# One test of all the integer weights in place of seven, in a four-layer kernel on one Trainium2 core

## The chip, the core and the metric

The kernel runs on one core of a Trainium2 chip (trn2). The metric is the time of one execution on the device in microseconds (us). The engines are TensorE (PE; PEld is its weight load), VectorE (DVE), ScalarE (ACT), GpSimd (POOL) and SyncE (SP, whose queue issues the DMAs here). They run at the same time and wait for each other through semaphores.

## What is computed

x has 1024 tokens of 512 floats. Four layers follow each other, each as x = x + layernorm(layer(layernorm(x))): linear attention with 8 key/value heads (a first memory M and z, of which only the output is used), a gated feed forward with integer weights, sliding-window attention, and a last matmul with 2-bit weights. The change touches the first two. The feed forward is

```
gate_w = gate_t.astype(f32) * gate_s[:, None]      # gate_t, up_t: (1792, 512) integers in -1..1
up_w   = up_t.astype(f32) * up_s[:, None]
down_w = down_t.astype(f32) * down_s[:, None]      # down_t: (512, 1792)
hidden = silu(x @ gate_w.T) * (x @ up_w.T)
out    = hidden @ down_w.T
```

## The kernel before

**Products.** Matrices are split into a high part (fp32r, rounded) and a low part (what is left), and a product is three matmuls: high by high, low by high, high by low (`product`, lines 1172 to 1174). For integer weights the high part is exact as long as the integers are small, the low part is all zeros, and the third matmul can go.

**Feed forward.** Its 1792 inner columns are 14 slices of 128, taken in 7 pairs. One slice is a 128x1536 tile of integers (gate, up and down weights), loaded by SP into one of two buffers `f_raw` (`load_slice`, line 330). POOL makes the high part, `f_hi`, one pair ahead (`split_slice`, `split_pair`), DVE the low part in three pieces (`slice_lo`, line 926), and there are two sets of each, for even and odd pairs. TensorE makes gate and up products of both slices (lines 1277, 1278) over the 1024 tokens in two halves, ACT silu and the high part of hidden, DVE hidden and its low part, and TensorE multiplies by the down weights, tile by tile of 128 tokens (lines 1283, 1284); DVE adds the results to acc (line 976).

**The test.** For every pair ACT squares the low parts of its two slices and sums them per partition (`square_lows`, line 675, 128x3072), TensorE sums over partitions by a matmul with ones (`sum_squares`, line 1269, in the middle of the down products of the pair before), and DVE copies the sum out of PSUM (`flag`, line 936). TensorE's sequencer then loads that value and branches (`either`): the branch for zero has two matmuls per product, the other one three. Pair 0 stands alone, pairs 1 to 4 are a loop over two pairs, 5 and 6 stand alone, and each has both branches.

**Linear attention** comes before it, 8 heads. For each, SP loads `a_raw` (320 KB) and `wo_raw` (1 MB) into one of two buffers. POOL splits and adds them (`prepare_head`: a_hi, a_lo, wo_pair, wo_sum, wos_hi, wos_lo, lines 456 to 477) when TensorE has done the projection of the head before. TensorE projects both halves of the tokens, multiplies M by the output weights of the next head (`m_times_wo`, which waits for wos_lo), and makes denominators (line 1232) and outputs. ACT makes exp, relu and sq_hi of each half, and mw_hi, the high part of M times Wo, which DVE needs at the start of the next head. DVE makes sq and sq_lo of each half, the denominators, eight additions to acc (line 869), and mw_lo. The heads from 2 on are loops over pairs of heads on every engine, so their waits are against registers. In these loops `wait_apart` puts a semaphore operation behind such a wait.

**Where feed forward and attention meet.** SP loads slices 0 and 1 at the start, before the heads; POOL splits them between the heads' preparations 3 and 4; DVE makes three pieces of their low parts at the start of head 6 and three at the start of head 7; ACT squares them behind head 7. Slices 2 and 3 are loaded as soon as the pieces are made. SP's queue is in order: a DMA whose wait isn't met holds up all behind it.

Of the kernel before, what the change touches and what calls it, by code (L numbers as in the profile page):

```python
# [5 lines left out]
F32 = mybir.dt.float32  # L6
F32R = mybir.dt.float32r
I32 = mybir.dt.int32
# [3 lines left out]
P = 128  # L12
# [23 lines left out]
DEN_STEP = 48  # L36


def build(nc, x_in, a_w, a_wo, a_z, a_bq, f_w, f_scale, down_s, l_qkv, l_wo, d_q, d_zp, d_scale, d_bias,
          rope, rope_turned, mask, ident_in, out):  # L40
    with ExitStack() as ctx:
# [24 lines left out]
        lo_squares = sb(ctx, "lo_squares", [P, 1])  # L66
        inexact = sb(ctx, "inexact", [1, 2])
# [25 lines left out]
        with ExitStack() as part:  # L93
# [7 lines left out]
            squares = sb(part, "squares", [P, 2, F_W])  # L101
            sb(part, "behind_linear_attention", [P, A_FLOATS - 5 * T - 2 * T - 6 * F_W - HID])
# [120 lines left out]
        squares_set = sem("squares_set")  # L223
        squares_summed = sem("squares_summed")
        inexact_set = sem("inexact_set")
# [80 lines left out]
        def _(sync):  # L306
# [27 lines left out]
            for s in range(2):  # L334
                load_slice(s, s)
# [19 lines left out]
            with sync.Fori(1, FT // 2) as i:  # L355
                for s in range(2):
                    sync.wait_ge(f_lo_set, 6 * i + 3 * s - 3)
                    load_slice(2 * i + s, s)
# [33 lines left out]
        def _(pool):  # L392
# [56 lines left out]
            def prepare_head(h, s, first):  # L449

                wait_apart(pool, a_loaded[s], 16 * (h // 2 + 1) if first else 16 * h[1])
                hh = h if first else h[0]
                if not first:
                    wait_apart(pool, mw_done, hh - 1)
                    wait_apart(pool, a_proj, 2 * hh - 2)
                nc.gpsimd.tensor_scalar(a_hi[:, s, :], a_raw[:, s, :], 1.0, 1.0, ALU.mult, ALU.mult)\
                    .then_inc(a_hi_set, 1)
                pool.wait_ge(a_hi_set, hh + 1)
                nc.gpsimd.tensor_tensor(a_lo[:, s, :], a_raw[:, s, :], a_hi[:, s, :].bitcast(F32), ALU.subtract)\
                    .then_inc(a_lo_set, 1)  # L460
                if first and h == 0:
                    for step in range(3, STEPS):
                        norm_step(0, step)
                pool.wait_ge(wo_loaded[s], 16 * (h // 2 + 1) if first else 16 * h[1])
                if not (first and h == 0):
                    pool.wait_ge(wo_summed, hh)
                nc.gpsimd.tensor_tensor(wo_pair[:], wo_raw[:, s, 0:2, :], wo_raw[:, s, 2:4, :], ALU.add)\
                    .then_inc(wo_pairs, 1)
                pool.wait_ge(wo_pairs, hh + 1)
                if not (first and h == 0):  # L470
                    pool.wait_ge(wos_lo_set, hh)
                nc.gpsimd.tensor_tensor(wo_sum[:], wo_pair[:, 0, :], wo_pair[:, 1, :], ALU.add).then_inc(wo_summed, 1)
                wait_apart(pool, wo_summed, hh + 1)
                nc.gpsimd.tensor_scalar(wos_hi[:, s, :], wo_sum[:], 1.0, 1.0, ALU.mult, ALU.mult)\
                    .then_inc(wos_hi_set, 1)
                pool.wait_ge(wos_hi_set, hh + 1)
# [5 lines left out]
            prepare_head(0, 0, True)  # L482
# [5 lines left out]
            prepare_head(1, 1, True)  # L488

            def split_slice(f, s, odd, loads, used):  # L490
                pool.wait_ge(f_loaded[s], 16 * loads)
                if used is not None:
                    wait_apart(pool, f_down, used)
# [5 lines left out]
            for s in range(2):  # L499
                split_slice(s, s, 0, 1, None)  # L500
            with pool.Fori(2, KV // 2) as i:
                for s in range(2):
                    prepare_head((2 * i + s, i + 1), s, False)
# [7 lines left out]
            pool.wait_ge(squares_set, 1)  # L511
            norm(1)

            for s in range(2):
                split_slice(2 + s, s, 1, 2, None)
            clear_acc(1)

            def split_pair(p, odd, used):
                for s in range(2):
# [1064 lines left out]
```

## Time and profile before

| | us |
|---|---|
| three runs | 1108.82, 1110.93, 1111.33 (median 1110.93) |
| span of the profiled execution | 1107.1 |
| time of that execution as a whole | not recorded; the median is 3.8 above the span |
| linear attention, with its norm | 0 to 160 |
| feed forward, to its norm | 160 to 335 |
| the rest | 335 to 1107 |
| TensorE busy, share of the span | 89% |
| mean granted TensorE clock | 0.970 |

The span goes from the first to the last instruction. A matmul of 128x512 is drawn 0.39 us long, but one starts every 0.23 us, since they are pipelined: TensorE's pace is read from the starts. "Issue" in the chain of waits is time in which an engine waited for nothing that the profile shows.

### The profile page before, as it was taken

The page shows a single profiled execution, that of the slowest core. Times are in us where ns is not written, and L with a number is a line of the kernel's source. Part 1 is how long each engine was busy: PE and PEld are TensorE (multiplying, and loading weights), DVE is VectorE, ACT ScalarE, POOL GpSimd, SP SyncE. Part 2 cuts the span into 40 slices and gives each one's busy share as a digit, 9 for nine tenths or more (in the row PEclk, how much of TensorE's full clock was granted, in tenths as well). Part 3 has the DMA queues.
Part 4 walks back from the last instruction along what each step waited for, and adds up shares of the span by engine and source line. Part 5 has one row for each costly group of instructions (what it writes and reads, how often), then busy time and mean ns, then how long its engine had stood idle before and what let it go on. Part 6 is the DMA issues. An engine that isn't in the chain of part 4 may idle for free.

```text
span 1107.1 us, 18196 instructions
## 1 busy us (share of the span) xinstructions
PE 986.6 (89%) x5894; PEld 861.1 (78%) x5894; DVE 805.6 (73%) x1785; ACT 414.1 (37%) x1025; POOL 451.7 (41%) x633
## 2 busy tenths in 40 slices
PE   5899958999993889999998999999899999999876
PEld 4677736777773788888887888888788898888755
DVE  5767886656659867777775877777677777777676
ACT  5133354333324333333332333334233433333553
POOL 6965163111106643433433333433343343475452
PEclk9999969999996999999999999999999999999898
DMA  9410101111103001011011011011010010011002
GB/s 349 152 64 36 58 1 58 58 58 57 67 1 144 11 1 58 1 39 59 1 40 60 1 39 58 1 38 59 2 39 18 41 39 1 30 55 33 1 1 76
DMA packets 12046, 52.71 MB, mean 48 GB/s; under 512 B 1712, under 2 KB 2096, under 8 KB 8880
## 3 DMA queue, kind: packets, MB, share of 16 engines
q1 hardware_dynamic: 11952, 51.47, 13.0%
q8 instruction: 57, 0.93, 0.3%
q14 instruction: 37, 0.30, 0.1%
HBM read 49.37 MB, written 2.10 MB: 46 GB/s over the span
## 4 chain that ended last, share of the span: by engine, by line
PE 67%; DVE 18%; issue 8%; POOL 4%; ACT 2%; DMA 0%; DVEq 0%; ACTq 0%; SPq 0%; POOLq 0%
PE bank L1172 16%; PE bank L1174 16%; PE bank L1173 15%; PE bank L1277 5%; PE bank L1278 5%; DVE q_by_sin L1026 3%; PE bank L1440 2%; PE bank L1400 2%; PE bank L1283 2%; PE bank L1284 2%; DVE pT_lo L1030 2%; DVE q_by_cos L1021 2%; DVE stats L796 2%; DVE stats L811 1%; DVE xn_lo L832 1%
## 5 line engine op out<-in xcount | busy, mean ns | idle before, releaser
L598 POOL TENSOR_SCALAR probs<-probs,row_inv 128x128 f32<-128x128 f32 (+1 forms) x256 | 104.9, 433 | 140.0 <-DVE row_inv L1145 140.0
L557 POOL TENSOR_TENSOR qT<-q_by_cos,q_by_sin 128x512 f32<-128x512 f32 x64 | 82.5, 1290 | 194.8 <-DVE q_by_sin L1026 194.8
L736 ACT ACTIVATE probs<-probs,neg_max 128x128 f32<-128x128 f32 (+1 forms) x256 | 113.6, 445 | 97.5 <-DVE neg_max L1055 97.5
L1021 DVE TENSOR_TENSOR q_by_cos<-bank,cos_sin_T 128x512 f32<-128x512 f32 x64 | 44.2, 691 | 108.7 <-PE bank L1174 107.2
L1400 PE MATMUL bank<-ident,probs 128*128 128x128 f32 x384 | 60.8, 284 | 34.8 <-DVE pT_lo L1030 27.1
L1026 DVE TENSOR_TENSOR q_by_sin<-bank,cos_sin_T 64x512 f32<-64x512 f32 x128 | 88.2, 689 | 4.0
L722 ACT ACTIVATE pT_hi<-bank 128x512 fp32r<-128x512 f32 x96 | 57.2, 597 | 71.2 <-PE bank L1400 71.2
L1172 PE MATMUL bank<-xn_hi,qkv_odd_hi 128*128 128x256 f32 x256 | 74.7, 292 | 5.9 <-issue 5.9
L1047 DVE CUSTOM_DVE_ANT_0 probs<-bank,masks 128x128 f32<-128x128 f32 (+1 forms) x256 | 78.0, 351 | 1.5 <-PE bank L1440 0.5
L728 ACT ACTIVATE oT_hi<-bank 128x512 fp32r<-128x512 f32 x64 | 37.6, 588 | 109.7 <-PE bank L1174 109.6
L1400 PEld LDWEIGHTS bank<-ident,probs 128*128 128x128 f32 x384 | 44.4, 144 | 43.0 <-DVE pT_lo L1030 34.6
L1172 PE MATMUL bank<-xn_hi,qkv_even_hi 128*128 128x256 f32 x256 | 74.1, 290 | 0.5 <-DVE q_by_sin L1026 0.5
L1030 DVE TENSOR_TENSOR pT_lo<-bank,pT_hi 128x512 fp32r<-128x512 f32 x96 | 65.4, 683 | 12.4 <-ACT pT_hi L722 10.6
L1173 PE MATMUL bank<-xn_lo,qkv_odd_hi 128*128 128x256 f32 x256 | 72.8, 284 | 0.0
L1174 PE MATMUL bank<-xn_hi,qkv_odd_lo 128*128 128x256 f32 x256 | 72.8, 284 | 0.0
L1174 PE MATMUL bank<-xn_hi,qkv_even_lo 128*128 128x256 f32 x256 | 72.6, 284 | 0.0
L1173 PE MATMUL bank<-xn_lo,qkv_even_hi 128*128 128x256 f32 x256 | 72.6, 284 | 0.0
L1035 DVE TENSOR_TENSOR oT_lo<-bank,oT_hi 128x512 fp32r<-128x512 f32 x64 | 43.9, 685 | 30.8 <-ACT oT_hi L728 30.8
L1191 PE MATMUL bank<-ident,acc 128*128 128x128 f32 x128 | 24.4, 347 | 43.9 <-ACT acc L630 38.8
L1277 PE MATMUL bank<-xn_hi,f_even_hi 128*128 128x512 f32 x128 | 53.2, 416 | 6.3 <-issue 3.2
L743 ACT ACTIVATE kT_hi<-bank 128x256 fp32r<-128x256 f32 x32 | 12.2, 383 | 121.6 <-PE bank L1384 121.6
L1191 PEld LDWEIGHTS bank<-ident,acc 128*128 128x128 f32 x128 | 19.4, 180 | 49.0 <-ACT acc L630 40.5
(182 smaller groups left out, 3308.5 us busy)
## 6 DMA issues: line engine op xcount, KB each, us to landing
f_raw<-f_w SPq DMA_DIRECT2D x14, 768.0 KB, 4.4
wo_raw<-a_wo SPq DMA_DIRECT2D x8, 1024.0 KB, 4.8
qkv_even_raw<-l_qkv SPq DMA_DIRECT2D x4, 1536.0 KB, 7.5
qkv_odd_raw<-l_qkv SPq DMA_DIRECT2D x4, 1536.0 KB, 6.7
lwo_even_raw<-l_wo SPq DMA_DIRECT2D x4, 1024.0 KB, 4.8
lwo_odd_raw<-l_wo SPq DMA_DIRECT2D x4, 1024.0 KB, 4.8
a_raw<-a_w SPq DMA_DIRECT2D x8, 320.0 KB, 3.1
x<-x_in SPq DMA_DIRECT2D x8, 256.0 KB, 4.5
```

What stands on the lines that cost most here:

```text
L557: nc.gpsimd.tensor_tensor(qT[:, b % 2, :, 2 * j:2 * j + 2, :].rearrange("p t h c -> p h t c"), q_by_cos[:].rearrange("p (h t c) -> p h t c ...
L598: nc.gpsimd.tensor_scalar(probs[:, c], probs[:, c], row_inv[:, j:j + 1], 1.0, ALU.mult, ALU.mult).then_inc(probs_set, 1)
L736: nc.scalar.activation(probs[:, c], probs[:, c], ACT.Exp, bias=neg_max[:, j:j + 1], scale=SCALE, accum_out=row_sum[:, j:j + 1]).then_inc(e ...
L1021: nc.vector.tensor_tensor(by_cos, q, cos_sin_T[:, 0, None, :].to_broadcast([P, G // 2, 2 * P]), ALU.mult).then_inc(q_cos, 1)
L1026: nc.vector.tensor_tensor(by_sin[to], q[source], tab, ALU.mult).then_inc(done, 1)
L1030: nc.vector.tensor_tensor(pT_lo[:, j, :], bank[2 + (j + 1) % 2][:, :], pT_hi[:, j, :].bitcast(F32), ALU.subtract).then_inc(pT_lo_set, 1)
L1047: nc.vector.tensor_tensor_reduce(out=probs[:, c], in0=bank[sbank][:, sc], in1=m, scale=1.0, scalar=LOWEST, op0=ALU.add, op1=ALU.max, accum ...
L1172: nc.tensor.matmul(o, lhs[0], rhs[0], start=start, stop=False)
L1173: nc.tensor.matmul(o, lhs[0], rhs[1], start=False, stop=False)
L1174: return nc.tensor.matmul(o, lhs[1], rhs[0], start=False, stop=stop)
L1277: nc.tensor.matmul(o, lhs[0], rhs[0], start=start, stop=False)
L1400: last = nc.tensor.transpose(bank[2 + (j + 1) % 2][:, h * P:(h + 1) * P], probs[:, o:o + P], ident[:])
```

## The change

The low parts are no longer tested. All 14 slices are loaded once during linear attention, for the test alone, and ACT sums the squares of the integers themselves: two slices behind each of the heads 0 to 6, into one column of `weight_squares` per slice. If the sum over all is not above 2^22, no integer is over 2^11, and all high parts are exact. One matmul, a reduction over 14 numbers and a comparison make one flag, and one branch chooses between two full versions of the seven pairs. The slices are tested in the order 2 to 13, 0, 1, so that `f_raw` holds slices 0 and 1 at the end; POOL splits them behind the last head's preparation, and DVE makes all six pieces of their low parts at the start of head 7. A load of a tested slice waits until the square of the slice two before it is made. The loops over heads and over pairs are written out on all engines, with constants in the waits. SP's order from head 2 on is: a_raw and wo_raw of head h, then slices 2h-2 and 2h-1 of the test's order. In the version for exact weights TensorE waits for POOL's high parts alone.

```diff
@@ sync @@
+            def check_slice(i):
+                if i >= 2:
+                    sync.wait_ge(weights_squared, i - 1)
+                load_slice(CHECK_ORDER[i], i % 2)
...
-            with sync.Fori(1, KV // 2) as i:
-                for s in range(2):
-                    sync.wait_ge(a_lo_set, 2 * i + s - 1)
-                    load_a(2 * i + s, s)
-                    sync.wait_ge(wo_pairs, 2 * i + s - 1)
-                    load_wo(2 * i + s, s)
...
+            for h in range(2, KV):
+                sync.wait_ge(a_lo_set, h - 1)
+                load_a(h, h % 2)
+                sync.wait_ge(wo_pairs, h - 1)
+                load_wo(h, h % 2)
+                for i in (2 * h - 2, 2 * h - 1):
+                    check_slice(i)
+            for f in range(2, FT):
+                sync.wait_ge(f_lo_set, 3 * (f - 1))
+                load_slice(f, f % 2)
@@ gpsimd @@
-            for s in range(2):
-                prepare_head((2 + s, 2), s, False)
-            for s in range(2):
-                split_slice(s, s, 0, 1, None)
-            with pool.Fori(2, KV // 2) as i:
-                for s in range(2):
-                    prepare_head((2 * i + s, i + 1), s, False)
+            for h in range(2, KV):
+                prepare_head(h, h % 2)
+            for f in range(2):
+                split_slice(f)
...
-            pool.wait_ge(squares_set, 1)
             norm(1)
@@ scalar @@
-                nc.scalar.activation(not_read, f_lo[odd][:, :, :].bitcast(F32), ACT.Square,
-                                     accum_out=lo_squares[:]).then_inc(squares_set, 1)
...
+            def square_weights(i):
+
+                act.wait_ge(f_loaded[i % 2], 16 * (i // 2 + 1))
+                if i:
+                    act.wait_ge(weights_squared, i)
+                nc.scalar.activation(qkv_even_hi[:, 0:F_W], f_raw[:, i % 2, :], ACT.Square,
+                                     accum_out=weight_squares[:, i:i + 1]).then_inc(weights_squared, 1)
+
+            for h in range(KV):
+                head(h, h % 2, h == 0)
+                if h < KV - 1:
+                    for i in (2 * h, 2 * h + 1):
+                        square_weights(i)
@@ vector @@
-            def flag(p, odd):
-                dve.wait_ge(squares_summed, p + 1)
-                nc.vector.tensor_scalar(inexact[:, odd:odd + 1], bank[0][0:1, 0:1], 1.0, None, ALU.mult)\
+            def flag():
+
+                dve.wait_ge(squares_summed, 1)
+                nc.vector.tensor_reduce(out=square_sum[:], in_=bank[0][0:1, 0:FT], axis=mybir.AxisListType.X,
+                                        op=ALU.add).then_inc(squares_added, 1)
+                dve.wait_ge(squares_added, 1)
+                nc.vector.tensor_scalar(inexact[:], square_sum[:], EXACT_SQUARE, None, ALU.is_gt)\
                     .then_inc(inexact_set, 1)
...
-            head(KV - 2, 0, False, False, (0, 1, 2))
-            head(KV - 1, 1, False, True, (3, 4, 5))
+            for h in range(KV):
+                head(h, h % 2, h == 0, h == KV - 1, range(6) if h == KV - 1 else ())
@@ tensor @@
+            def sum_squares():
+
+                pe.wait_ge(weights_squared, FT)
+                nc.tensor.matmul(bank[0][0:1, 0:FT], ones[:], weight_squares[:], start=True, stop=True)\
                     .then_inc(squares_summed, 1)
...
             def pair(exact, p, odd, first, last):
+                pe.wait_ge(f_hi_set if exact else f_lo_set, 2 * (p + 1) if exact else 6 * (p + 1))
...
-                    if t == TILES - 4 and not last:
-                        pe.wait_ge(silu_set, 4 * p + 4)
-                        sum_squares(p + 1)
-
-            def either(p, odd, first, last):
-                wait_apart(pe, f_lo_set, 6 * (p + 1))
-                wait_apart(pe, inexact_set, p + 1)
-                low = pe.value_load(inexact[0:1, odd:odd + 1].bitcast(I32))
-                with pe.If(low == 0):
-                    pair(True, p, odd, first, last)
-                with pe.Else():
-                    pair(False, p, odd, first, last)
+
+            def pairs(exact):
+                for p in range(FT // 2):
+                    pair(exact, p, p % 2, p == 0, p == FT // 2 - 1)
...
+            pe.wait_ge(inexact_set, 1)
+            low = pe.value_load(inexact[0:1, 0:1].bitcast(I32))
+            with pe.If(low == 0):
+                pairs(True)
+            with pe.Else():
+                pairs(False)
```

## Rows read from the trace of the kernel before

**Rows 1.** The page, parts 1 and 2: span, busy time of each engine.

```profile
span 1107.1 us, 18196 instructions
...
PE 986.6 (89%) x5894; PEld 861.1 (78%) x5894; DVE 805.6 (73%) x1785; ACT 414.1 (37%) x1025; POOL 451.7 (41%) x633
```

**Rows 2.** Chain of waits, 186 to 313 us: start, us, what.

```profile
188.43 0.12 PE bank L1269 x2
188.55 0.43 PE bank L1283
...
191.55 1.68 issue
193.24 0.49 PE bank L1277
193.73 0.23 PE bank L1278
...
265.11 0.36 PE bank L1277
```

**Rows 3.** Who waited for whom, 160-340 us: total us, times, longest.

```profile
PE bank L1277 <- issue: 6.4, 4, 1.7
```

**Rows 4.** By stretch: length, PE, PEld, DVE, ACT, POOL busy, clock, DMA.

```profile
193.24:312.06 118.82, 114.06 (x491) 89.86 (x491) 77.23 (x119) 40.19 (x50) 13.77 (x9) 1.00 0.16 56
```

**Rows 5.** DMA queues at 191-193.5, 194.5-216, 287-289 us: packets, MB, share.

```profile
q8 instruction: 1, 0.02, 3.1%
...
q8 instruction: 1, 0.02, 0.3%
...
DMA packets 0, 0.00 MB, mean 0 GB/s; under 512 B 0, under 2 KB 0, under 8 KB 0
```

**Rows 6.** Engines in order of time, before pair 5: start, length, engine, instruction.

```profile
286.79 0.14 DVE L936 TENSOR_SCALAR inexact<-bank 1x1 f32<-1x1 f32 x1
...
287.77 0.39 PE L1277 MATMUL bank<-xn_hi,f_odd_hi 128*128 128x512 f32 x1
```

**Rows 7.** ACT in order of time, heads 3, 7; idle before in brackets.

```profile
73.32 0.69 ACT L655 ACTIVATE expq<-bank,bq 128x512 f32<-128x512 f32 x1 [8.32 <-PE bank L1174]
...
136.58 0.63 ACT L664 ACTIVATE sq_hi<-sq 128x512 fp32r<-128x512 f32 x1 [0.76 <-DVE sq L881]
137.12 2.75 ACT L675 ACTIVATE qkv_even_hi<-f_even_lo 128x3072 fp32r<-128x3072 f32 x1
```

**Rows 8.** The page, part 6: DMA issues, KB each, us to landing.

```profile
f_raw<-f_w SPq DMA_DIRECT2D x14, 768.0 KB, 4.4
wo_raw<-a_wo SPq DMA_DIRECT2D x8, 1024.0 KB, 4.8
...
a_raw<-a_w SPq DMA_DIRECT2D x8, 320.0 KB, 3.1
```

**Rows 9.** All engines in order of time, heads 3 and 4.

```profile
77.18 0.49 PE L1172 MATMUL bank<-mw_hi,sq_hi 128*128 128x512 f32 x1 [0.16 <-DVE sq_lo L887]
...
78.42 2.84 POOL L467 TENSOR_TENSOR wo_pair<-wo_raw 128x1024 f32<-128x1024 f32 x1
...
80.26 1.56 DVE L887 TENSOR_TENSOR sq_lo<-sq,sq_hi 128x512 fp32r<-128x512 f32 x1
...
83.86 1.30 POOL L477 TENSOR_TENSOR wos_lo<-wo_sum,wos_hi 128x512 fp32r<-128x512 f32 x1
...
90.43 0.39 PE L1172 MATMUL bank<-wos_hi,a_hi 128*128 128x512 f32 x1
```

**Rows 10.** DVE in order of time, start of head 7.

```profile
130.10 1.88 DVE L931 TENSOR_TENSOR f_even_lo<-f_raw,f_even_hi 128x512 fp32r<-128x512 int32 x3
...
133.23 0.69 DVE L881 SCALAR_TENSOR_TENSOR sq<-expq,reluq 128x512 f32<-128x512 f32 x1 [1.24 <-ACT reluq L657]
```

**Rows 11.** Chain of waits, from the projection's end in head 7.

```profile
131.50 0.02 issue
...
131.93 0.69 ACT expq L655
```

More of the change, by code:

```diff
@@ L448, in _, with prepare_head @@
             pool.wait_ge(consts_set, 3)
[L449 to L455, printed above, removed]
+            def prepare_head(h, s):
+                pool.wait_ge(a_loaded[s], 16 * (h // 2 + 1))
+                if h >= 2:
+                    pool.wait_ge(mw_done, h - 1)
+                    pool.wait_ge(a_proj, 2 * h - 2)
@@ L463, in prepare_head @@
                         norm_step(0, step)
-                pool.wait_ge(wo_loaded[s], 16 * (h // 2 + 1) if first else 16 * h[1])
-                if not (first and h == 0):
-                    pool.wait_ge(wo_summed, hh)
+                pool.wait_ge(wo_loaded[s], 16 * (h // 2 + 1))
+                if h:
+                    pool.wait_ge(wo_summed, h)
                 nc.gpsimd.tensor_tensor(wo_pair[:], wo_raw[:, s, 0:2, :], wo_raw[:, s, 2:4, :], ALU.add)\
                     .then_inc(wo_pairs, 1)
-                pool.wait_ge(wo_pairs, hh + 1)
@@ L481, in _ @@
                 norm_step(0, step)
-            prepare_head(0, 0, True)
+            prepare_head(0, 0)
             for h in range(KV):
@@ L664, in head @@
                     nc.scalar.activation(sq_hi[:, c], sq[:, c], ACT.Copy).then_inc(sq_hi_set, 1)
-            head(0, 0, True)
-            head(1, 1, False)
-            def square_lows(p, odd, first):
-                act.wait_ge(f_lo_set, 6 * (p + 1))
-                if not first:
-                    act.wait_ge(squares_summed, p)
-                not_read = qkv_even_hi[:].rearrange("p (s n) -> p s n", s=2) if first else squares[:]
-                nc.scalar.activation(not_read, f_lo[odd][:, :, :].bitcast(F32), ACT.Square,
-                                     accum_out=lo_squares[:]).then_inc(squares_set, 1)
-            with act.Fori(1, KV // 2) as i:
-                for s in range(2):
-                    head(2 * i + s, s, False)
-            square_lows(0, 0, True)
+            def square_weights(i):
[9 more added lines that the diff above has]
+                        square_weights(i)
             norm(1)
@@ L921, in head @@
                 if last:
-                    flag(0, 0)
+                    flag()
                     norm_step(1, 2)
@@ L977, in pair @@
                         .then_inc(f_acc, 1)
-                    if t == TILES - 3 and not last:
-                        flag(p + 1, 1 - odd)
                     if last and t % 2 == 1:
@@ L998, in _ @@
                 qkv_low(0, 0, k)
-            with dve.Fori(0, (PAIRS - 3) // 2) as i:
-                pair(2 * i + 1, 1, False, False)
-                pair(2 * i + 2, 0, False, False)
-            pair(PAIRS - 2, 1, False, False)
-            pair(PAIRS - 1, 0, False, True)
+            for p in range(1, PAIRS):
+                pair(p, p % 2, False, p == PAIRS - 1)
             for s in range(CHUNKS - 1, STEPS - 1):
```

101 lines of the change are left out of this document (34 added, 67 removed).

## The prediction, made before the changed kernel ran

> **What bounds the kernel now.** I read the page first. The span is 1107.1 us and TensorE is busy for 89% of it [rows 1], so the question is where TensorE stands still around the change. The stages follow from the program's order in time: linear attention runs to about 150 us, the feed forward from 160 to 335 us, and sliding attention and the last layer take the rest. The diff touches the first two alone.
>
> The next view is the chain of waits through the feed forward. It is TensorE from end to end: matmuls at 0.23 us each, with nothing of DVE, ACT or POOL in it between 171 and 327 us, except at the seams between pairs. There are six seams (pairs 0 to 6). At four of them the chain holds 1.54 to 1.68 us of "issue", in which TensorE waits for nothing that the profile shows, and the matmul behind it costs 0.49 instead of 0.23. At the seam before pair 4 there is only a first matmul of 0.36, and before pair 5 nothing [rows 2]. In the middle of each pair's down projection stand two passes of the squares' matmul (0.12), and the matmul behind them takes 0.43 [rows 2]. The waits of TensorE in this stretch, grouped, give the stalls together: 6.4 us, four times, 1.7 the longest [rows 3].
>
> Why four seams and not six? The queue of instruction loads tells: one packet lands inside the stall before pair 1 (so too before pairs 2, 3 and 6), and none moves around the seam before pair 5 [rows 5]. There the same flag, value load and branch were done: the flag was written at 286.79 and the next pair's first matmul began at 287.77, directly behind the last one [rows 6]. So the test itself fits into 0.98 us under the last matmuls; the 1.6 us stall is the fetch of code that a jump over the other branch needs.
>
> What a rule says against this: the Trainium skill ("Advanced Engine Details and Errata", Control Flow Timing) prices a branch at about 51 ns and a compare-and-branch at about 108 ns. By these alone six seams would hold under 1 us, and the change would give some 3 us with the squares' matmuls. The trace disagrees at four seams of six. The Trainium skill has the missing part on another page ("Runtime: NRT & Kernel Launch", Instruction fetch mechanics): fetching ahead is sequential, and a taken branch out of the fetched window waits for a DMA. With that rule the trace agrees: the packets of rows 5 lie in the stalls.
>
> **The change, part by part.**
>
> Feed forward, removed. (a) The four stalls: 6.4 us [rows 3] (in the chain 1.68 + 1.64 + 1.59 + 1.54 = 6.45). (b) The restart after each: 0.49 - 0.23 = 0.26, four times, and 0.36 - 0.23 = 0.13 at pair 4: 1.2 us. (c) Six of the seven squares' matmuls (the first stays, outside the pairs): 0.12 + 0.43 - 0.23 = 0.32 each, 1.9 us. Sum 9.5 us. A check from another side: pairs 1 to 5 last 118.82 us from first matmul to first matmul [rows 4]; five times 96 matmuls at 0.2333 are 112.0, so 6.8 is lost there, and the seam before pair 1 with pair 0's squares adds 1.94 + 0.32: 9.1 us. I take 9.3. All of it lies on the path.
>
> Does something else come late once TensorE no longer pauses? The splits of POOL wait for the end of a pair, one pair ahead of use. In pairs 1 to 5 DVE is busy 77.23 of 118.82 us, ACT 40.19 and POOL 13.77 [rows 4]; over 112 us they still have room, and the squares leave ACT besides. A pair's weights land 4.4 us after their issue [rows 8], and the issue follows DVE's subtractions, a good 9 us ahead of the pair's end. Nothing.
>
> The code now runs straight through seven pairs of about 230 TensorE instructions. One jump is left, over the unused branch, behind pair 6; TensorE waits for the norm there from 327 to 354 us anyway. The branch into pair 0 lies under TensorE's 1.67 us wait for xn_lo, as it does now. Both nothing.
>
> Linear attention, added on ACT: 14 squares over 128x1536 int32. Not shown; the nearest row is the square over 128x3072 f32, 2.75 us, with a short read of the sum behind it [rows 7]. Bounds for one: half of it, 1.4, and all of it, 2.75 (were int32 twice as slow). Through the 128x512 copy at 0.63 [rows 7] it is 0.63 + 1024 x 0.83 ns = 1.5, and I take 1.6 with the accumulator. Two per head are 3.2 us, 5.9 at the upper bound. They stand behind sq_hi; ACT does mw_hi there and then idles 8.3 us until TensorE's next projection ends [rows 7]. DVE reads mw_hi only behind its eight additions to acc, some 6 us later. So a cover of 8.3 us hides 3.2, and 5.9 at the worst: zero. Were it gone, the next Exp would be late, then sq, and TensorE's output products would wait. Square follows the Copy without a table load [rows 7].
>
> SP's queue: the slices stand in front of the heads' loads, so load 5 of a_raw goes out behind squares 4 and 5, that is at 64.5 (where ACT ends sq_hi of head 2) + 3.2 = 67.7 or so, with slices 6 and 7 (65.9 and 67.5) just before it. Served one behind the other, 65.9 + 4.4 + 4.4 + 3.1 gives 77.8 for a_raw, and 4.8 more, 82.6, for wo_raw [rows 8]. POOL takes up wo_raw at 78.42, so it might be up to 4.2 us late; its wos_lo ends at 85.16 now, and TensorE reads it at 90.43, 5.3 us later [rows 9]. Zero again, and the same distances hold in heads 4, 6 and 7. But 4.2 of 5.3 is not far off, and a rival below starts here.
>
> DVE: three of the six subtractions of slices 0 and 1 move from head 6 to head 7, 3 x 0.63 = 1.9 us, in front of its first sq. DVE idles 1.24 us there now [rows 10], and sq is on the chain: +0.64 us, and the rest of head 7 and the norm hang on DVE. At best the delay is zero, at worst 1.9. In head 6 they leave an idle stretch: nothing. The flag becomes a reduction over 1x14 and a comparison instead of one operation of 0.14 [rows 6], on DVE's chain before the norm: one more and a wait, +0.2 (0.13 to 0.4).
>
> POOL: its splits of slices 0 and 1 move from 54.2 to about 116-119, beside DVE's work of head 6: between zero and 0.9 (sq_lo takes 1.56 beside POOL's work [rows 9], where operations of its size take 0.69 without it [rows 10]); I take zero, as TensorE has slack in that head.
>
> Unrolled heads: ACT's Exp begins 0.43 us after the projection ends, behind register work [rows 11]. With constants that goes; TensorE waits for it only in head 3, 0.16 us idle plus 0.26 of restart [rows 9]: -0.4. In head 7 the six subtractions cover it.
>
> Sum: -9.3 + 0.64 + 0.2 - 0.4 = -8.9 us, 1098.2 us of span. The profiled execution has only its span on record; the median of the three runs is 1110.93, 3.8 above it, and I keep that difference: **1102.0 us**.
>
> **The rivals.**
> (1) The unrolled heads give more. If 0.5 us of register work were on the path in all six looped heads: 3 us more, 1099. Against: TensorE's projection of the other half covers it in five of six. Chance 0.10.
> (2) The stalls stay in part, as straight code must be fetched too, some 230 instructions per pair. If each of six page changes cost 1.5 us, the time would be 1102 + 9 = 1111, no change; if half of them, 1106.5. Against: packets of the same queue also land in the middle of pairs (between 194.5 and 216 us, for one [rows 5]), where TensorE never pauses. Chance 0.10, half of it for no change. The branch prices of the Trainium skill (above), taken alone, would leave a gain of 3 us and 1108; the stalls of rows 3 are the evidence against them, and I give that no more than a part of this chance.
> (3) Slower: the loads of a head, queued behind two slices that wait for ACT's squares, come too late for POOL. It costs from the point where POOL is over 5.3 us late in heads 4 to 7 [rows 9], and turns the result from 7.6 us late (four times 2.3 is 9), that is where wo_raw needs 17.7 us from issue to landing; at 9 us late it is 4 x 3.7 = 15 us, 1117. For: one queue, 2.9 MB at once. Against: 4.8 us for wo_raw, and 16.7 us for the four loads one behind the other [rows 8]. Chance 0.03.
> (4) The change picks the wrong branch. The squares' sum is some 1.8 million (14 x 128 x 1536 weights, two thirds of them +-1), under 2^22 = 4.2 million, so the flag is 0. If not, 48 more matmuls per pair: 7 x 48 x 0.2333 = 78 us, 1180. Chance 0.01.
>
> **How the numbers follow.** The forecast has 0.76. Its own bounds: -0.6 to +1.3 for the subtractions, +0.2 for the flag, +0.9 for POOL beside DVE, 0.2 for the two ways to the first term, and the spread of the runs shown (1108.82 to 1111.33), 1.3 either way: 1099.5 to 1105.5. Rival 1 and the better half of rival 2 widen it to 1098.0 to 1106.5. Within 0.2% means within 2.2 us, about what a measurement of this kernel can tell from no change. Faster: 0.76 + 0.10 + 0.05 and a bit of the rest, 0.92; same 0.04; slower 0.04.
>
> **What would show it.** Right: no issue of over 0.3 us and no instruction packet with TensorE idle between 171 and 325 us, pairs of 22.4 us, the first norm 0 to 1 us later, and two ACT squares of about 1.5 us in each idle stretch of heads 0 to 6. Wrong: a wait of TensorE for wos_lo in heads 4 to 7; 0.49 us matmuls inside the pairs; or a time over 1106.5.

## The result: 1.7% faster, two fifths of it from a loop the change does not touch

| | before | after |
|---|---|---|
| runs (us) | 1108.82 to 1111.33 (4) | 1090.32, 1090.60, 1091.46, 1093.50 |
| median | 1110.95 | 1091.03 |
| profiled execution: span | 1107.1 | 1091.6 |
| mean granted clock | 0.970 | 0.968 |

The ratio is 0.983 (0.981 to 0.985): 19.9 us less, where 8.9 were forecast. The time lies 7 us below the range. In a later sitting it was 1089.63 against 1108.50, again 0.983. The profiled execution of after is the slowest of its four (1093.5, 1.9 above its span), and that of before, by the same distance, the fastest of its; so the spans differ by 15.5 only.

Sliding attention runs through 32 slots, and in nearly every one TensorE makes a group of eight score products (L1440, now L1404). On every engine slots 5 to 28 are a loop of three passes over eight slots, so the loop jumps back twice. The stages of both kernels, between starts of the same instructions: TensorE's first gate product, the second pair's first, the first transpose of the norm behind the feed forward, the second and the thirtieth group of score products, and the end ("after, again" is experiment 11, "all straight" experiment 10):

```
us             start  pair 0  pairs 1-6+norm  to slots  28 slots  tail
before         160.0   33.2       152.8         53.6      603.5   103.9
after          159.5   32.0       145.2         53.6      595.6   105.8
after, again   160.3   29.3       145.1         52.3      595.2   102.9
all straight   160.0   30.8       145.2         53.7      591.9   102.7
```

The feed forward gives 1.3 + 7.6 = 8.9 us (33.24 + 152.80 against 31.98 + 145.15). Sliding attention, whose code is the same, gives 7.9. That is what I had missed. The last stage is 1.9 us longer in this trace of after, and 1.0 shorter in the second one.

The page of after, parts 1, 3 and 6 [rows 1, 8]:

```profile
span 1091.6 us, 17699 instructions
...
PE 981.9 (90%) x5882; PEld 860.1 (79%) x5882; DVE 804.8 (74%) x1780; ACT 416.3 (38%) x1039; POOL 450.7 (41%) x633
...
HBM read 58.81 MB, written 2.10 MB: 56 GB/s over the span
...
f_raw<-f_w SPq DMA_DIRECT2D x26, 768.0 KB, 4.3
wo_raw<-a_wo SPq DMA_DIRECT2D x8, 1024.0 KB, 9.0
...
a_raw<-a_w SPq DMA_DIRECT2D x8, 320.0 KB, 7.0
```

Both loads of a head now take about twice as long to land, being queued behind two slices; no wait in linear attention is longer for it (wos_lo holds TensorE once for 0.3 us, as before). By stretch, pairs 1 to 5 [rows 4]:

```profile
191.51:303.05 111.54, 111.54 (x482) 90.03 (x481) 77.69 (x114) 26.09 (x40) 15.30 (x10) 1.00 0.18 59
```

118.82 us have become 111.54, and TensorE is busy in all of them. The chain of waits at the seam before pair 1 [rows 2]:

```profile
191.43 0.24 PE bank L1255
191.67 0.23 PE bank L1248
```

Neither issue nor a slow first matmul. Now the unforeseen part. The kernel of before, TensorE in order of time, where the loop over the slots of sliding attention jumps back for the first time (idle before an instruction in brackets):

```profile
601.23 0.36 PE L1172 MATMUL bank<-xn_hi,qkv_odd_hi 128*128 128x256 f32 x1 [0.41 <-issue]
601.42 0.28 PE L1173 MATMUL bank<-xn_lo,qkv_odd_hi 128*128 128x256 f32 x1
601.54 0.28 PE L1174 MATMUL bank<-xn_hi,qkv_odd_lo 128*128 128x256 f32 x1
604.02 0.39 PE L1172 MATMUL bank<-xn_hi,qkv_odd_hi 128*128 128x256 f32 x1 [2.20 <-issue]
...
605.33 0.41 PE L1174 MATMUL bank<-xn_hi,qkv_odd_lo 128*128 128x256 f32 x1
605.55 0.41 PE L1172 MATMUL bank<-xn_hi,qkv_odd_hi 128*128 128x256 f32 x1
```

The same place in the kernel after:

```profile
591.90 0.36 PE L1148 MATMUL bank<-xn_hi,qkv_odd_hi 128*128 128x256 f32 x1 [0.43 <-issue]
592.10 0.28 PE L1149 MATMUL bank<-xn_lo,qkv_odd_hi 128*128 128x256 f32 x1
592.21 0.28 PE L1150 MATMUL bank<-xn_hi,qkv_odd_lo 128*128 128x256 f32 x1
592.33 0.28 PE L1148 MATMUL bank<-xn_hi,qkv_odd_hi 128*128 128x256 f32 x1
```

Before, three matmuls run, then TensorE stands 2.20 us, and soon afterwards matmuls start every 0.21 us instead of every 0.12. By stretch, with the granted clock third from the right, before:

```profile
604.00:610.00 6.00, 5.98 (x38) 5.98 (x39) 1.61 (x3) 1.07 (x3) 0.00 (x0) 0.72 0.01 4
779.00:785.00 6.00, 5.89 (x38) 5.89 (x39) 1.67 (x3) 1.07 (x3) 0.00 (x0) 0.73 0.01 3
```

and after, in the six microseconds behind the same jump:

```profile
592.00:598.00 6.00, 6.00 (x52) 6.00 (x53) 3.09 (x6) 1.67 (x4) 3.21 (x8) 1.00 0.03 7
```

The price of a jump shows in the distance of the score groups around it (the third in each list is the first behind the jump, in after the second). Before:

```profile
569.30 1.05 PE L1440 MATMUL bank<-kT,qT 128*128 128x128 f32 x8
590.59 1.05 PE L1440 MATMUL bank<-kT,qT 128*128 128x128 f32 x8
616.44 1.05 PE L1440 MATMUL bank<-kT,qT 128*128 128x128 f32 x8
```

After:

```profile
581.25 1.05 PE L1404 MATMUL bank<-kT,qT 128*128 128x128 f32 x8
603.16 1.05 PE L1404 MATMUL bank<-kT,qT 128*128 128x128 f32 x8
```

A slot takes 21.3 us; the one with the jump took 25.85 and takes 21.91, and the one with the second jump 26.36 against 22.10: 8.2 us in two jumps (the other 26 slots are 0.3 longer together). 5.1 of the 8.2 are less issue (5.9 against 0.8 us), and the other 3.1 go with the lower clock behind it.

The theory for the experiments: TensorE's code comes in blocks (an instruction packet is 0.02 MB [rows 5]), and what a jump costs depends on where its target lies in a block. The Trainium skill ("Runtime: NRT & Kernel Launch", Instruction fetch mechanics) has blocks of 256 instructions, fetched one after the other, and a wait where a jump leaves the part fetched. By my count of the compiled program's instructions the loop's top was 9 ahead of a block's end before (about the three matmuls and their waits that ran before the stall); the change puts 1123 instructions more in front of it, and the top is now 166 ahead. These places are counted, not measured, and experiments 3 and 4 show that the count is off by some instructions. The rival: something else in the change (waits written with constants, the missing test) makes sliding attention faster.

### The profile page after: what moved, and what is told of

Same layout as the page of the kernel before. It is cut to its first block, busy times and chain, and to the rows that moved or that the text cites. A ratio compares the mean times of both kernels' runs of the same rounds, so it can differ in the third digit from the quotient of the medians.

```text
span 1091.6 us, 17699 instructions
## 1 busy us (share of the span) xinstructions
PE 981.9 (90%) x5882; PEld 860.1 (79%) x5882; DVE 804.8 (74%) x1780; ACT 416.3 (38%) x1039; POOL 450.7 (41%) x633
## 4 chain that ended last, share of the span: by engine, by line
PE 66%; DVE 20%; issue 8%; POOL 4%; ACT 1%; DVEq 0%; DMA 0%; ACTq 0%; POOLq 0%
PE bank L1148 16%; PE bank L1150 15%; PE bank L1149 15%; PE bank L1248 5%; PE bank L1249 5%; DVE q_by_sin L1002 3%; PE bank L1404 3%; PE bank L1364 2%; PE bank L1254 2%; PE bank L1255 2%; DVE pT_lo L1006 2%; DVE q_by_cos L997 2%; DVE stats L778 2%; DVE stats L793 1%; DVE xn_lo L814 1%
## 5 line engine op out<-in xcount | busy, mean ns | idle before, releaser
L718 ACT ACTIVATE probs<-probs,neg_max 128x128 f32<-128x128 f32 (+1 forms) x256 | 113.5, 445 | 97.5 <-DVE neg_max L1031 97.5
```

What stands on the lines that cost most here:

```text
L718: nc.scalar.activation(probs[:, c], probs[:, c], ACT.Exp, bias=neg_max[:, j:j + 1], scale=SCALE, accum_out=row_sum[:, j:j + 1]).then_inc(e ...
```

## The experiments

Each is given with its own runs of before on the same chip; "two jumps" are the slots with the first and second jump back of sliding attention's loop.

**1. The kernel of before, its later code shifted.** 50 matmuls that never run stand in the unused branch of the last pair.

```diff
                 with pe.Else():
                     pair(False, p, odd, first, last)
+                    for _ in range(50 if last else 0):
+                        nc.tensor.matmul(bank[0][:, :], f_hi[odd][:, 0, 0:P], xn_hi[:, 0, 0:HALF], ...)
```

> The kernel before, with 50 matmuls (100 instructions) more at the end of the last pair's branch for inexact weights, which never runs. Nothing that runs is changed; only all of TensorE's code behind it lies 100 instructions further on. Theory (place of the code): in the kernel before, the top of the sliding attention's loop lies some 9 instructions ahead of the end of a 256-instruction block of instruction loads, as three matmuls run after each jump back and then 2.20 and 2.39 us are lost; moved by 100, it lies as in the changed kernel. Expected: both stalls go, the periods with a jump back fall from 25.85 and 26.37 us to about 22, and the time falls by 7 to 9 us, to 1102 to 1104. The feed forward stays as it is (four stalls). Rival (the feed forward's or the linear attention's change brings the loss down the line, or it was luck of single runs): the time stays within 1 us of the kernel before and the stalls of 2.2 us are there.

1102.45 us against 1110.39, ratio 0.993 (0.991 to 0.996). Nothing that is executed has changed. The waits of TensorE in 400 to 1000 us, in the kernel of before (who waits for what: us in all, times, longest):

```profile
PE bank L1172 <- issue: 5.9, 4, 2.4
```

and here:

```profile
PE bank L1172 <- issue: 1.4, 2, 0.7
```

Two jumps: 22.06 and 22.16 us; the feed forward keeps its stalls (6.1 us of issue). All as expected: 8 us hang on the place of the code alone (5 to 10 by the interval; 28 slots take 595.7 us instead of 603.5).

**2. The changed kernel, shifted back to the bad place.** The same 79 times in its unused branch.

> The changed kernel, with 79 matmuls (158 instructions) more at the end of the branch for inexact weights, which never runs. Theory (place of the code): the loop's top comes to lie 8 instructions ahead of a block's end, three matmuls run and then TensorE stands for about 2.2 us at each of the two jumps back, its granted clock falls behind that, and the time rises by 7 to 9 us to 1098 to 1100. Rival: code that never runs costs nothing, the time is that of the changed kernel, 1090 to 1093.

1097.62 us (1096.49 to 1098.31), ratio 0.988 (0.985 to 0.991). Two jumps: 26.1 and 27.4. TensorE at the first:

```profile
592.99 0.55 PE L1148 MATMUL bank<-xn_hi,qkv_odd_hi 128*128 128x256 f32 x1 [3.25 <-issue]
593.34 0.41 PE L1149 MATMUL bank<-xn_lo,qkv_odd_hi 128*128 128x256 f32 x1
```

The changed kernel loses 6.6 us against its first runs (1091.03), 8.0 against its second (1089.63); 1098 to 1100 were expected. The rival falls. Not as expected is the stall's form: it stands ahead of the first matmul, in one piece of 3.25 and 3.52 us, and not behind the third.

**3. The same with 71**, so that the top is counted 24 instructions ahead of a block's end.

> The changed kernel, with 71 matmuls that never run, so that the sliding attention's loop starts 24 instructions ahead of its block's end and not 8. Theory (the next block is fetched when the one before it is entered): some ten matmuls run behind the jump, 1.2 us, and then TensorE stands for 1.0 to 1.6 us in place of 2.2 or more; the time is between the changed kernel and the one moved by 158, 1094 to 1098. Rival (only whether a block's end is near at all decides): the same 2.2 to 3.5 us and 1097.6.

1094.97 us, ratio 0.988 (0.985 to 0.991); two jumps: 25.7 and 25.8.

```profile
589.38 0.28 PE L1148 MATMUL bank<-xn_hi,qkv_odd_hi 128*128 128x256 f32 x1
591.53 0.36 PE L1149 MATMUL bank<-xn_lo,qkv_odd_hi 128*128 128x256 f32 x1 [1.87 <-issue]
591.70 0.42 PE L1150 MATMUL bank<-xn_hi,qkv_odd_lo 128*128 128x256 f32 x1
```

The stall moves with the place: at both jumps seven matmuls run before it, and it lasts 1.87 and 1.68 us. Expected were some ten matmuls and 1.0 to 1.6 us, so neither the theory's numbers nor the rival's (2.2 us or more) were met; the time was. My count of where a block ends is off by some five instructions.

**4. The feed forward's half alone.** The kernel of before with TensorE's seven pairs in one branch, tested by pair 0's squares only (the squares and flags of pairs 1 to 6 are left out), filled up so that the slot loop's top stays where it was.

```diff
-            either(0, 0, True, False)
-            with pe.Fori(0, (FT // 2 - 3) // 2) as i:
...
+            with pe.If(low == 0):
+                pairs(True)
+            with pe.Else():
+                pairs(False)
+                for _ in range(73):
+                    nc.tensor.matmul(...)
```

> The kernel before, with its feed forward's seven pairs written out in one branch on TensorE alone, decided by pair 0's low parts; the test of pairs 1 to 6 is left out (ACT's squares, TensorE's matmuls, DVE's flags). Heads, loads and the other engines' loops stay. Matmuls that never run bring the sliding attention's loop to the same place in its block as in the kernel before (246 of 256, 247 before). My sum's terms alone: -9.3 us (8.8 if the difference of the two traces is the better measure), so 1101.5 to 1102.5, with the sliding attention's two stalls of 2.2 us still there. Rival (place of the code is not what counts): the stalls of the sliding attention go here too, and the time is 1092 to 1095.

1099.30 us (1098.65 to 1103.64) against 1110.39, ratio 0.990 (0.987 to 0.993): 11 us by the medians, 2 more than expected, but 7.9 in the trace's feed forward, with no issue there. The slots keep their stalls (26.3 and 27.1):

```profile
PE bank L1167 <- issue: 4.8, 2, 2.4
PE bank L1166 <- issue: 1.3, 2, 0.8
```

One matmul runs behind the first jump before the stall here, three in the kernel of before and in experiment 5, though my count puts all three loops within one instruction of each other: the count does not tell to the instruction where the stall comes. With experiment 1 the medians of the two halves make 7.9 + 11.1 = 19.0 us, of the change's 19.9; the interval of the second alone reaches from 8 to 15 us, so that they meet so closely is luck. By the traces' stages the halves are 7.8 and 7.9.

**5. Short jumps.** The kernel of before, its unused branches reduced to one matmul (117 in the last, to keep the place of the slot loop). Tests and flags stay.

```diff
                 with pe.Else():
-                    pair(False, p, odd, first, last)
+                    for _ in range(117 if last else 1):
+                        nc.tensor.matmul(...)
```

> The kernel before with its seven tests, flags, value loads and branches as they are, but with a single matmul in each branch for inexact weights (that branch's computation is left out; it never runs), and matmuls that never run behind the last one, so that the sliding attention's loop keeps its place in its block (246 of 256). Now the jump at the end of a pair goes 3 instructions on and not 200 to 330. Theory (the seams' stalls are the fetch of code behind a long jump): TensorE's four stalls of 1.54 to 1.68 us and their slow first matmuls go, 6.4 + 1.0 us, the squares' matmuls stay, the sliding attention's stalls of 2.2 us stay: 1102 to 1104, pairs 1 to 5 last 113.5 to 114 us in place of 118.82. Rival (the stall is the flag, the value load and the branch themselves): the seams keep 1.5 us or more, and the time is within 1.5 us of the kernel before.

1101.51 us against 1108.45, ratio 0.993 (0.990 to 0.995). No issue between 170 and 325 us, and pairs 1 to 5 in 114.38 us instead of 118.82 (113.5 to 114 expected). So value load, test and branch fit under the last matmuls, and the 6.4 us of [rows 3] are the price of jumping over 200 to 330 instructions.

The slot loop keeps its stalls (5.5 us of issue, 2.1 the longest), but the two jumps take 25.2 and 24.4 us, not 25.85 and 26.36: 28 slots are 2.7 us shorter than in before. Six microseconds behind each stall:

```profile
599.00:605.00 6.00, 5.79 (x37) 5.78 (x37) 2.12 (x4) 1.07 (x3) 0.00 (x0) 0.72 0.02 4
773.00:779.00 6.00, 5.93 (x51) 5.93 (x51) 3.18 (x5) 1.67 (x4) 0.97 (x1) 1.00 0.01 4
```

Behind the second of two equal stalls (2.12 and 2.11 us) the clock stayed at full, and that jump is the cheapest of the ten with a stall of 1.7 us or more (two each in before and in experiments 2 to 5). So the lower clock is a price of its own, which comes behind most of these stalls but not behind all. By the medians the change is 6.9 us here, by the stages 6.4 in the feed forward and 2.7 in the slots, with 1.8 lost between them.

**6. Every square twice** (changed kernel; ACT does 28 of them).

```diff
+                nc.scalar.activation(qkv_even_hi[:, F_W:2 * F_W], f_raw[:, i % 2, :], ACT.Square,
+                                     accum_out=again_squares[:, i:i + 1])
```

> The changed kernel with every one of ACT's 14 squares made twice (the second sum is not used), 3.2 us more work of ACT in each of the heads 0 to 6. ACT still idles 4.46 us there in the changed kernel. Theory (my zero for the squares): no change, within 1 us of 1091, and 1.2 us or so of idle time are left. Rival (the squares delay something else, mw_hi or the loads that wait for them): each head gets later, 1 us or more per head, 1096 or more.

1093.15 us (1091.24 to 1097.40) against 1108.45, ratio 0.987 (0.984 to 0.990). That is 2 us above the changed kernel's first median, where at most 1 was expected, and far from the 1096 of the rival; the interval touches the changed kernel's own (0.981 to 0.985), so the times neither show nor exclude a loss of 1 to 3 us. The trace shows more. ACT behind head 2 in the changed kernel:

```profile
63.86 1.47 ACT L667 ACTIVATE qkv_even_hi<-f_raw 128x1536 fp32r<-128x1536 int32 x1
65.24 0.18 ACT L667 ACTIVATION_READ_ACCUMULATOR qkv_even_hi<-f_raw 128x1 f32 x1
65.51 1.49 ACT L667 ACTIVATE qkv_even_hi<-f_raw 128x1536 fp32r<-128x1536 int32 x1
66.90 0.19 ACT L667 ACTIVATION_READ_ACCUMULATOR qkv_even_hi<-f_raw 128x1 f32 x1
67.00 0.58 ACT L642 ACTIVATE mw_hi<-bank 128x512 fp32r<-128x512 f32 x1
72.04 0.69 ACT L651 ACTIVATE expq<-bank,bq 128x512 f32<-128x512 f32 x1 [4.46 <-PE bank L1150]
```

and DVE at the start of head 7 with the squares twice:

```profile
130.17 0.69 DVE L845 TENSOR_TENSOR mw_lo<-bank,mw_hi 128x512 fp32r<-128x512 f32 x1 [0.97 <-ACT mw_hi L643]
130.78 3.69 DVE L916 TENSOR_TENSOR f_even_lo<-f_raw,f_even_hi 128x512 fp32r<-128x512 int32 x6
```

The four heads from 51 to 112 us take 60.8 us instead of 60.3, and in head 7 mw_lo now waits for mw_hi, and all behind it up to the norm is 1.0 us late (21.72 us from the additions ahead of mw_lo to those ahead of the flag, instead of 20.7). The first to need ACT's time is mw_lo, which reads mw_hi 2 us after it is made in the changed kernel, not the next Exp with its 4.5 us.

**7. Two slices tested, not fourteen** (changed kernel; 12 loads and 12 squares are left out, so only slices 0 and 1 are covered).

```diff
-CHECK_ORDER = tuple(range(2, FT)) + (0, 1)
-CHECK_LOADS = FT // 2
+CHECK_ORDER = (0, 1)
+CHECK_LOADS = 1
```

> The changed kernel with 2 of its 14 slices squared and summed: the other 12 loads (9.4 MB) and 12 squares of ACT in linear attention are left out, so that the test covers slices 0 and 1 alone. Theory (squares and their loads lie under cover; the small differences at the start are the layout and the clock): the time is the changed kernel's within 0.3%, that is 1088 to 1094 us, ratio to the kernel before 0.980 to 0.985; TensorE's first output products begin within 0.5 us of the changed kernel's 159.5 us. Rival (the moved test has a price that was hidden in the total, through the loads behind the slices in SP's queue or ACT's time): the first feed forward product is 1 to 3 us earlier and the time 1087 to 1089 with the changed kernel's at 1090 or above.

1089.72 us, ratio 0.983 (0.980 to 0.987), beside 1089.63 for the changed kernel in the same sitting. The first gate product begins at 160.8 us, 160.3 in the changed kernel of that sitting, and not 1 to 3 us earlier as the rival had it. No price of the moved test, with its 9.4 MB, shows in time or trace.

**8. Three of the six low parts back in head 6** (changed kernel; SP holds slice 2 until all squares are made), in two sittings.

```diff
-                head(h, h % 2, h == 0, h == KV - 1, range(6) if h == KV - 1 else ())
+                head(h, h % 2, h == 0, h == KV - 1, ((0, 1, 2), (3, 4, 5))[h - KV + 2] if h >= KV - 2 else ())
```

> The changed kernel, with three of the six subtractions of slices 0 and 1 moved back to the start of head 6 (and the loads of slices 2 on waiting for the last square). My term for them was +0.64 us: expected 0.3 to 0.7 us under the changed kernel, in the trace the norm's first statistics that much earlier against the start of head 7. Rival (DVE is not what sets head 7): no difference.

> The changed kernel with three of the six lower subtractions of slices 0 and 1 back in head 6, on the same chip as the changed kernel itself. Theory (the lower subtractions in front of head 7's sq cost 0.4 to 0.7 us on DVE's chain to the norm): 0.3 to 1 us less than the changed kernel of this call, less than five rounds tell for certain; the first feed forward product 0.3 to 0.7 us earlier. Rival (DVE's chain has slack there): the same first product within 0.2 us.

1089.44 us (ratio 0.983) and 1089.11 us (0.982): no difference that these runs can tell. DVE's head 7 in the changed kernel [rows 10]:

```profile
129.03 3.69 DVE L913 TENSOR_TENSOR f_even_lo<-f_raw,f_even_hi 128x512 fp32r<-128x512 int32 x6
132.64 0.69 DVE L863 SCALAR_TENSOR_TENSOR sq<-expq,reluq 128x512 f32<-128x512 f32 x1
```

and with the pieces split, second sitting:

```profile
130.12 1.88 DVE L914 TENSOR_TENSOR f_even_lo<-f_raw,f_even_hi 128x512 fp32r<-128x512 int32 x3
132.95 0.69 DVE L864 SCALAR_TENSOR_TENSOR sq<-expq,reluq 128x512 f32<-128x512 f32 x1 [0.95 <-ACT reluq L654]
```

DVE's way through head 7, from the four additions to acc ahead of mw_lo to the four ahead of the flag, is 20.15 us in both sittings, against 20.66 and 20.72 in the changed kernel: 0.5 us, as the term had it (0.64) but too small for a timing. TensorE's first gate product gains less: 0.22 us in the second sitting (160.05 against 160.27), between theory and rival.

**9. Kernel 8 with TensorE's slot loop written out.**

```diff
-            slots(pe, slot)
+            for g in range(KV):
+                for b in range(4):
+                    slot(g, g % 2, b, True, g or b >= 1, g or b >= 2)
```

> The changed kernel with its six subtractions split over heads 6 and 7, and TensorE's loop of the sliding attention written out, so that it never jumps back. The periods with a jump back are 21.9 and 22.1 us in the changed kernel against 21.2 for the others: expected -1.6 us against the changed kernel for the jumps, and -0.6 for the subtractions: 1088 to 1090. Rival (what is left in those periods comes from the other engines' jumps): no change against lows_split, 1089.4, and periods of 21.9 stay.

1090.06 us (1087.82 to 1090.56), ratio 0.982 (0.980 to 0.985): no issue is left on TensorE, but the two slots still take 21.6 and 21.7, and the time is that of experiment 8 (1089.44, 1089.11), as the rival had it, by which the rest of a jump's price lies with the other engines. In these two slots TensorE waits 1.3 and 1.4 us for pT_lo, elsewhere 0.9.

**10. Kernel 8 with the slot loop written out on every engine.**

```diff
-            with eng.Fori(0, (KV - 2) // 2) as i:
-                for s in range(2):
-                    for b in range(4):
-                        slot(2 * i + 1 + s, (1 + s) % 2, b, True, True, True)
+            for g in range(1, KV - 1):
+                for b in range(4):
+                    slot(g, g % 2, b, True, True, True)
```

> The changed kernel with its three lower subtractions back in DVE's head 6 and the loop of sliding attention written out on every engine, not on TensorE alone. Theory (what a jump back costs is TensorE's fetch of code; written out on TensorE alone, groups of sliding attention still took 21.6 us where the loop turned, against 21.2 elsewhere, from register work of the others): the two groups behind a turn take 21.2 to 21.4 us, no issue over 0.4 us on TensorE, and the time is 1087.5 to 1090. Rival (the rest, 0.4 us a turn, is not from the other engines' jumps): 21.6 us stay, the time equals that of the kernel with TensorE alone written out (1090.1, of which 1 us is noise).

1085.37 us (1083.96 to 1085.94), ratio 0.978 (0.975 to 0.981): the fastest kernel here, 3.7 us below experiment 8's in the same sitting (1089.11, 1086.70 to 1090.47), from which it differs by the loop alone. It is more than the 1087.5 to 1090 expected. The two slots take 21.13 and 21.15 us, and nearly all others lie 0.1 below their 21.22 as well: 591.9 us for 28 slots against 595.2. In the waits of TensorE from 400 to 1000 us, the changed kernel (second sitting) has

```profile
PE bank L1364 <- DVE pT_lo L1006: 25.7, 28, 1.0
PE bank L1148 <- issue: 0.8, 2, 0.5
```

and this one

```profile
PE bank L1364 <- DVE pT_lo L1006: 24.5, 29, 0.9
```

This line has one wait more than the one above. Over the same 28 slots the waits for pT_lo are 25.8 us in kernel 8, 26.5 in kernel 9 and 23.7 in kernel 10: 2.1 of the 3.2 us. Since kernel 9 gained nothing, this puts the difference into the loops of the other engines, ahead of pT_lo for the most part. That they alone would do it, with TensorE's loop left, no run shows, nor which of their instructions it is.

**11. The changed kernel again.**

> The changed kernel itself once more, beside the others of this call. Theory and rival both expect 1089.5 to 1094 us. It is there for what differs from execution to execution: if the clock at the first feed forward pair (full in some traces, low in others) goes with the layout of the code, its first pair takes 32.0 us again, as in its first trace; if it goes with the execution, the pair may take 29.3.

1089.63 us. Its first pair takes 29.3 us where the first trace had 32.0, with the same code, so the clock there is not fixed by the layout of the code. From 170 to 180 us, in the first trace and in this one:

```profile
170.00:180.00 10.00, 9.80 (x31) 7.85 (x32) 5.31 (x9) 4.04 (x6) 3.42 (x5) 0.70 0.00 0
```

```profile
170.00:180.00 10.00, 9.07 (x40) 7.46 (x41) 6.92 (x11) 4.68 (x8) 4.17 (x7) 1.00 0.06 7
```

## Why the prediction was wrong, by its own steps

**The step that failed** is in its first paragraph: "The diff touches the first two alone." The whole trace behind 335 us, sliding attention with it, was so put at nothing, because its instructions are the same. They are, but 1123 more TensorE instructions in front of them move the place of a loop's top in the code, and the loop jumps back twice. In before that cost 4.6 and 5.1 us a jump above a slot's 21.3, in after 0.6 and 0.8; 8.2 us, and experiments 1 to 3 switch it on and off with code that never runs. The view that shows it was at hand: the waits of TensorE in 400 to 1000 us have one line of issue, "5.9, 4, 2.4", nearly as long as the 6.4 us of [rows 3] on which my forecast stood, and the page of before has it too:

```profile
L1172 PE MATMUL bank<-xn_hi,qkv_odd_hi 128*128 128x256 f32 x256 | 74.7, 292 | 5.9 <-issue 5.9
```

I took the waits of the stretch that the diff names, and of no other. That the stall came four times, not twice, is 0.4 to 0.9 in front of the first matmul and the 2.2 to 2.4 behind the third.

**The feed forward** (-9.3): -8.9 in the profiled pair of traces. Pairs 1 to 5 gave 7.3 (6.8 by my check from them), pair 6 with the norm 0.4, and pair 0 only 1.3 instead of 2.3, since its clock was lower in this trace of after (0.70 against 0.83 from 170 to 180 us). Stalls, restarts and squares' matmuls went as told [rows 2, 3]; experiment 5 bears out that the jump, and not the test, was the cost. The mechanism was right, but the packets of [rows 5] are weaker evidence than the forecast made of them. The one before pair 1 begins in the stall, at 192.76, but ends at 194.00, 0.76 us after TensorE has gone on; so do those before pairs 2 and 3, and before pair 6 it begins at 312.07, when the stall is over. They come with the stalls, but none ends where a stall ends.

**Low parts in head 7** (+0.64): +0.5 (experiment 8). **Flag**: the reduction and comparison stand before the norm's next statistics, 0.18 more than the single operation of [rows 6] cost there; +0.2 was told. **Unrolled heads** (-0.4): the four periods between waits for sq_lo, 51.08 to 111.94 before and 50.54 to 110.88 after, are 60.34 us instead of 60.86: 0.5. From the first of these waits to the first gate product all three together leave 108.99 us against 108.92: +0.1, where +0.4 was told.

**Squares at nothing**: right (1.47 and 0.18 each, 1.6 told; experiments 6 and 7). But I named the wrong reader: with the squares doubled it is mw_lo that comes late, not Exp. **Loads**: right; wo_raw lands 9.0 us after its issue, 4.8 before [rows 8], far from the 17.7 at which rival 3 begins.

**Rival 2** (straight code must be fetched and stalls TensorE): no issue from 171 to 325 us in any kernel with straight pairs. The packet that was put against it, between 194.5 and 216 us, is no evidence: it begins at 214.24, less than 2 us ahead of the stall before pair 2, not in the middle of a pair. The trace of after has what it takes, packets at 220.0, 251.0 and 279.7 us, each with TensorE at work. The first of them, by the queues from 219 to 222 us:

```profile
q8 instruction: 1, 0.02, 2.1%
```

**Rival 1** had the right sign of the miss and the wrong place. I had no rival that lay outside the stages of the diff, so the range could not hold the result. (The forecast's own bounds add up to 1099.9 to 1105.9, not 1099.5 to 1105.5; it changes nothing.)

**What is left**: 8.9 + 8.2 of the 19.9 us are accounted for by place, and 2 to 3 us are not. Pair 0 at the full clock, 29.3 us instead of 32.0, would be enough, which is argued and not shown. It had that in 8 of the 10 traces of kernels with the new test, and in none of the 4 of kernels with the old one (31.4 to 34.1, of which stall and squares' matmuls are at most 2.3). Whether the change brings it, or the moment at which the pair begins, stays open. The last stage also varies, 102.5 to 105.8 us over all traces.

## What to carry to other kernels

An edit that moves code also changes what later jumps cost: look for issue on TensorE at every loop's turn in the whole trace, not only in the stage that is edited, and give such a loop a term or a rival. A loop that jumps back a few times with a long body is better written out (on all engines), or its top kept away from the place where the stall comes; the same source can be 6 to 8 us slower or faster by code that never runs. Work hidden in an engine's idle time is free only up to its nearest reader, and doubling the hidden work finds that reader.

## What the runs showed of the hardware

**The place of a jump's target decides the stall.** With the target 165 or 166 instructions ahead of a block's end by the count, TensorE stood 0.3 to 0.75 us at a jump back; 24 ahead 0.65 and 1.0 us, and 1.7 to 1.9 more behind seven matmuls; 9 or 10 ahead 0.4 to 0.9, and 2.1 to 2.4 more behind one or three matmuls; 8 ahead 3.25 and 3.52 in one piece. The Trainium skill ("Runtime: NRT & Kernel Launch", Instruction fetch mechanics) calls the crossing of a block's end "mostly hidden"; in straight code that agrees (no issue between 171 and 325 us in after), a few instructions behind a jump it does not (2.20 us in before).

**A short loop was not fetched again.** In before no packet of the instruction queue moves between 242.5 and 309.1 us, that is in the second pass of the feed forward's loop (pairs 3 and 4) and in pair 5, and the seams before pairs 4 and 5 have no stall. In experiment 5 none moves between 217.1 and 288.4 us, which takes in the jump back before pair 3, and that costs no issue. The loop of before has 1040 TensorE instructions by the count, the slot loop 2363, and that one loads packets and stands at each jump back. The same page of the Trainium skill gives TensorE room for 2048 instructions and elsewhere two blocks only; the runs fit the first.

**The stall is not all of the price.** Behind 2.2 us without work the granted clock was 0.72 over six microseconds, part of them at the lower of its levels (1.2 and 2.4 GHz), and matmuls of 128x256 started 0.21 us apart instead of 0.12; behind 0.43 us it stayed at 1.00, and once behind 2.11 us too (experiment 5). Of the 8.2 us saved some 3 are of this kind.
